# Local attention in eight array tiles, with values made behind the weighing

## The diff under test

Keys and values lose their zero blocks. Each head of a pair is a matmul of its own, on the 64 partitions of its own: row tile h, column tile w, 64 columns, into bank h. That makes 64 matmuls for scores and 64 for weighing on eight array tiles. Scores come first in a tile, weighing after the queries' and keys' projections, V0 and V1 behind the weighing. The wait for the staged values stands ahead of the masks. ScalarE copies values and keys in one instruction for all 128 partitions. VectorE scales the outputs after rotating queries, and W is added ahead of the gated products.

```diff
-        k_t = sb("k_t", [P, 2, GROUPS, 2 * KEYS])
-        values = sb("values", [P, 2, 4, 2, GROUPS, DH])
+        k_t = sb("k_t", [P, 2, GROUPS, KEYS + WIN])
+        values = sb("values", [P, 2, 4, GROUPS, DH])
...
-        ORDER = [[V0, V1, Q0, Q1, O0, O1, QT0, QT1, K0, K1, KT0, KT1, PT0, PT1, W],
...
+        FLOW = [[M0, M1, Q0, Q1, K0, K1, E0, E1, V0, V1, QT0, QT1, KT0, KT1, O0, O1, PT0, PT1, W],
+                [M0, M1, Q0, Q1, K0, K1, E0, E1, V0, V1, QT0, QT1, KT0, KT1, O0, O1, PT0, PT1, CENTER, W, VAR],
+                [M0, M1, Q0, Q1, K0, K1, E0, E1, V0, V1, QT0, QT1, KT0, KT1, SPREAD, O0, O1, PT0, PT1, W, G0, U0, G1, U1, G2, U2],
+                [M0, M1, Q0, Q1, K0, K1, E0, E1, V0, V1, QT0, QT1, KT0, KT1, DOWN, O0, O1, PT0, PT1, W]]
+        ORDER = [[v for v in flow if v not in HEADS] for flow in FLOW]
+        BANK = {M0: 0, M1: 1, Q0: 4, Q1: 5, K0: 2, K1: 3, E0: 6, E1: 7, V0: 0, V1: 1, QT0: 4, QT1: 5, KT0: 0, KT1: 1, O0: 4, O1: 5,
+                PT0: 6, PT1: 7, W: 0}
...
+        ACT_ORDER = [[V0, Q0, V1, Q1, QT0, QT1, KT0, KT1, O0, O1, PT0, K0, PT1, K1],
...
-                for g in range(half * HALF, (half + 1) * HALF):
-                    at = (g % HALF) * P
+                for g in range(GROUPS):
                     for w in range(4):
-                        keys = k_t[:, p, g, :].rearrange("p (h k) -> p h k", k=KEYS)[:, :, WIN * w:WIN * w + DH]
-                        mm = pe.matmul(score(half)[windows[w], at:at + P], q_t[:, p, g, windows[w]], keys, start=False, stop=(g % HALF == HALF - 1))
+                        for h in range(2):
+                            mm = pe.matmul(score(h)[windows[w], g * DH:(g + 1) * DH], q_t[rows[h], p, g, windows[w]],
+                                           k_t[rows[h], p, g, WIN * w:WIN * w + DH], start=False, stop=(g == GROUPS - 1))
...
+                            mm = pe.matmul(weighed_bank(h)[windows[w], g * DH:(g + 1) * DH], probs_t[rows[h], g, windows[w]],
+                                           values[rows[h], p, w, g, :], start=True, stop=True)
...
                         for v in (M0, M1):
                             bank_free(g, q, v)
+                        pe.wait_ge(keys_staged, 32 * (n + 1))
+                        pe.wait_ge(values_staged, 128 * (n + 1))
+                        pe.wait_ge(act_took, count("act", g - (q == 0), (q - 1) % 4, KT1))
                         put_masks(4 * in_batch(u) + q)
-                        pe.wait_ge(act_took, count("act", g - (q == 0), (q - 1) % 4, PT1))
-                        pe.wait_ge(values_staged, 128 * (n + 1))
-                        for v in (E0, E1):
+                        make_scores(p)
+                        for v in FLOW[q]:
+                            bank = BANKS[q][v]
+                            if v == E0:
+                                weigh((n_in_layer(u, q) - 1) % VALUES)
...
-                    act.activation(values[0:DH, slot, window, 0, :, :], by_head(src)[0:DH], ACT.Copy)
-                    dst, src, func = values[DH:P, slot, window, 1, :, :], by_head(src)[DH:P], ACT.Copy
+                    dst, src, func = values[:, slot if values_slot is None else values_slot, window, :, :], by_head(src), ACT.Copy
...
-                    take_outs(n)
-                    for half in range(2):
-                        shift(half, n)
...
                     for v in (Q0, Q1):
                         rope(v, n + 2, 4 * in_batch(u) + q + 2, bank[v], at(v))
+                    take_outs(n, 1 - q % 2)
```

More of the change, by code:

```diff
@@ L1404, in local_stack @@
         q_t = sb("q_t", [P, 2, GROUPS, P])
-        k_t = sb("k_t", [P, 2, GROUPS, 2 * KEYS])
-        values = sb("values", [P, 2, 4, 2, GROUPS, DH])
-        neg_max, sums, inverse = sb("neg_max", [P, H]), sb("sums", [P, H]), sb("inverse", [P, H])
-        probs, probs_t = sb("probs", [P, S]), sb("probs_t", [P, GROUPS, P])
-        outs, outs_t = sb("outs", [P, S]), sb("outs_t", [P, 8, P])
+        k_t = sb("k_t", [P, 2, GROUPS, KEYS + WIN])
+        values = sb("values", [P, 2, 4, GROUPS, DH])
+        neg_max, sums, inverse = sb("neg_max", [P, 2, GROUPS]), sb("sums", [P, 2, GROUPS]), sb("inverse", [P, 2, 2, GROUPS])
+        probs, probs_t = sb("probs", [P, GROUPS, 2, DH]), sb("probs_t", [P, GROUPS, P])
+        outs, outs_t = sb("outs", [P, GROUPS, 2, DH]), sb("outs_t", [P, 8, P])
         x_chunk, xn, sq, xc = sb("x_chunk", [P, CH]), sb("xn", [P, CH]), sb("sq", [P, CH]), sb("xc", [P, CH])
@@ L1424, in local_stack @@
         LOADS = 2
+        VALUES = 2
         MADE_CREDIT = 2
@@ new lines, in local_stack @@
+        ORDER = [[v for v in flow if v not in HEADS] for flow in FLOW]
+        BANK = {M0: 0, M1: 1, Q0: 4, Q1: 5, K0: 2, K1: 3, E0: 6, E1: 7, V0: 0, V1: 1, QT0: 4, QT1: 5, KT0: 0, KT1: 1, O0: 4, O1: 5,
+                PT0: 6, PT1: 7, W: 0}
+        BANKS = [BANK, {**BANK, CENTER: 4, VAR: 1},
+                 {**BANK, SPREAD: 4, O0: 5, O1: 0, W: 1, G0: 4, U0: 5, G1: 2, U1: 6, G2: 7, U2: 3},
+                 {**BANK, DOWN: 4, O0: 5, O1: 0, W: 1}]
+        ACT_ORDER = [[V0, Q0, V1, Q1, QT0, QT1, KT0, KT1, O0, O1, PT0, K0, PT1, K1],
+                     [V0, Q0, V1, Q1, QT0, QT1, KT0, KT1, O0, O1, PT0, K0, PT1, CENTER, K1],
+                     [V0, Q0, V1, Q1, QT0, QT1, KT0, KT1, O0, O1, PT0, K0, PT1, K1, G0, G1, G2],
+                     [V0, Q0, V1, Q1, QT0, QT1, KT0, KT1, O0, O1, PT0, K0, PT1, K1]]
@@ L1449, in local_stack @@
+        EXP_AT, BIAS_AT = [V0, V0], PT0
         DVE_ORDER = [[Q0, Q1, K0, K1, W],
                      [Q0, Q1, K0, K1, W, VAR],
-                     [Q0, Q1, SPREAD, K0, K1, U0, U1, U2, W],
+                     [Q0, Q1, SPREAD, K0, K1, W, U0, U1, U2],
                      [Q0, Q1, K0, K1, DOWN, W]]
@@ L1457, in local_stack @@
         LAST = [O0, O1, W, CENTER, VAR, SPREAD, G0, U0, G1, U1, G2, U2, DOWN]
-        LAST_BANK = {E0: 2, E1: 3, O0: 4, O1: 5, W: 6, CENTER: 7, VAR: 0, SPREAD: 1, G0: 2, U0: 3, G1: 4, U1: 5, G2: 6, U2: 7, DOWN: 0}
+        LAST_BANK = {E0: 6, E1: 7, O0: 4, O1: 5, W: 2, CENTER: 3, VAR: 0, SPREAD: 1, G0: 2, U0: 3, G1: 4, U1: 5, G2: 6, U2: 7, DOWN: 0}
         TAKERS = {"unit": ORDER, "act": ACT_ORDER, "dve": DVE_ORDER}
@@ L1470, in count, with n_in_layer @@
             return start + PER_GROUP[kind] * g + sum(len(orders[v]) for v in range(q)) + orders[q].index(u) + 1
+        def n_in_layer(u, q):
+            return 4 * u + q
         def taken_by(u):
@@ L1476, in bank_before @@
         def bank_before(q, u):
-            here = HEADS + ORDER[q]
-            for back, r, units in ((0, q, here[:here.index(u)]),) + tuple(
-                    (int(q - d < 0), (q - d) % 4, HEADS + ORDER[(q - d) % 4]) for d in range(1, 4)):
+            for back, r, units in ((0, q, FLOW[q][:FLOW[q].index(u)]),) + tuple(
+                    (int(q - d < 0), (q - d) % 4, FLOW[(q - d) % 4]) for d in range(1, 4)):
                 for old in reversed(units):
@@ L1494, in wrapped @@
             return (u + by) % NCH
-        score = lambda half: psum[:, half, :]
-        weighed_bank = lambda half: psum[:, 2 + half, :]
+        score = lambda h: psum[:, h, :]
+        weighed_bank = lambda h: psum[:, 6 + h, :]
+        rows = [slice(0, DH), slice(DH, P)]
         windows = [slice(WIN * w, WIN * w + WIN) for w in range(4)]
@@ L1553, in stage_keys @@
                 for h in range(2):
-                    rows = slice(h * DH, (h + 1) * DH)
-                    sp.dma_start(k_t[rows, 1 - p, :, h * KEYS:h * KEYS + WIN], k_t[rows, p, :, bass.ds(h * KEYS + P + ends * (1 - 2 * h) * KEYS, WIN)]).then_inc(keys_staged, 16)
+                    sp.dma_start(k_t[rows[h], 1 - p, :, 0:WIN], k_t[rows[h], p, :, bass.ds(P + ends * WIN, WIN)]).then_inc(keys_staged, 16)
             def stage_values(to):
@@ L1560, in stage_values @@
                     low, high = slice(h * DH, h * DH + WIN), slice(h * DH + WIN, (h + 1) * DH)
[L1561 to L1564, removed]
+                    sp.dma_start(values[low, to, 0, :, :], values[high, (to - 1) % VALUES, 3, :, :]).then_inc(values_staged, 16)
+                    sp.dma_start(values[high, to, 0, :, :], values[low, to, 1, :, :]).then_inc(values_staged, 16)
+                    sp.dma_start(values[low, to, 2, :, :], values[high, to, 1, :, :]).then_inc(values_staged, 16)
+                    sp.dma_start(values[high, to, 2, :, :], values[low, to, 3, :, :]).then_inc(values_staged, 16)
             def group(l, u, first=False, last=False):
@@ L1574, in group @@
                     sp.wait_ge(act_took, count("act", g, q, V1))
-                    stage_values(1 - p)
+                    stage_values((4 * u + q + 1) % VALUES)
                     if q == 2 and last:
@@ L1659, in turn_unit, with turn_pairs @@
                 mm.then_inc(unit, 1)
+            def turn_pairs(src, bank):
+                for m in range(4):
+                    mm = pe.transpose(psum[:, bank, m * P:(m + 1) * P], src[:, m, :, :].rearrange("p h d -> p (h d)"), consts["ident"])
```

(112 more changed lines are left out.)

12 lines of the change are left out of this document (removed).

## The program it belongs to

```python
for i in range(6):
    x = attn_layer(shift_tokens(x), Wqkv[i], q_scale[i], k_scale[i], Wo[i]) + x
    x = ffn_layer(shift_tokens(x), ln_g[i], ln_b[i], W1[i], b1[i], W2[i], b2[i]) + x

# attn_layer: 16 heads of 64; q and k are normalised, scaled and rotated
# local_attention: windows of w = 32 queries, each over its own and the previous window
bk2, bv2 = look(bk), look(bv)                       # 64 keys and values for each window
sim = jnp.einsum('bhwie,bhwje->bhwij', bq, bk2) * 8.0
sim = jnp.where(mask, -jnp.finfo(sim.dtype).max, sim)
out = jnp.einsum('bhwij,bhwje->bhwie', jax.nn.softmax(sim, -1), bv2)
```

## Where the time went without the edit

| what | value |
| --- | --- |
| time, median of 3 runs | 7323.25 us (7322.42 to 7333.04) |
| the profiled execution: its own time, its span | 7323.65 us, 7321.9 us |
| granted TensorE clock, mean | 0.973 |
| PE, DVE, ACT, POOL busy in 5000 to 5200 us | 187.5, 157.1, 137.1, 151.8 us |
| V0 and V1, start to the next unit's start | 1.87 us a tile |
| queries' and keys' projections, start to next start | 1.82 and 1.72 us a tile |
| median time of a copy of values from issue to landing | 2.0 us |
| ACT copies of values and of keys (64 x 512) | 583 to 592 ns each, four of each a tile |
| feed-forward's projections in q = 2 | six, 0.86 us from one to the next |

### Its profile

The page is one execution under the profiler, slowest core; times in us unless marked ns, Lnnn a source line. Parts: engine busy times, 40 slices in busy tenths (PEclk is TensorE's granted clock), DMA queues, the critical chain, the costliest instruction groups (busy, mean ns, idle before and its releaser), DMA issues. The chain is left out here.

```text
span 7321.9 us, 158672 instructions
## 1 busy us (share of the span) xinstructions
PE 6728.4 (92%) x55494; PEld 3927.1 (54%) x55494; DVE 4934.4 (67%) x10360; ACT 4003.5 (55%) x7175; POOL 3192.8 (44%) x1555
## 2 busy tenths in 40 slices
PE   7999999989989989999699999999999999999998
PEld 3444444444444444444366666666666666666665
DVE  5666666666633346555477777777777777777776
ACT  3454445544523324444466666666666666666665
POOL 1101110111000001111477777777777777777775
PEclk9999999999989979999799999999999999999999
DMA  0000000000000000000112222222222222122122
GB/s 33 4 1 1 4 1 1 4 1 1 1 24 0 0 9 1 1 1 1 41 44 46 59 50 44 44 65 44 44 62 46 45 60 50 43 44 66 43 46 56
DMA packets 334456, 206.79 MB, mean 28 GB/s; under 512 B 240521, under 2 KB 268849, under 8 KB 333249
## 3 DMA queue, kind: packets, MB, share of 16 engines
q1 hardware_dynamic: 333632, 196.17, 11.3%
HBM read 39.70 MB, written 2.10 MB: 6 GB/s over the span
## 5 line engine op out<-in xcount | busy, mean ns | idle before, releaser
L1617 POOL TENSOR_TENSOR D_roped<-D_by_cos,D_by_sin 128x1024 f32<-128x1024 f32 x388 | 919.7, 2370 | 845.9 <-DVE D_by_sin L1927 845.9
L1619 POOL TENSOR_TENSOR D_rnorm<-D_norm_c,const_minus_half 128x16 f32<-128x16 f32 x388 | 1134.8, 2925 | 0.0
L488 DVE TENSOR_REDUCE A_att_part_max<-A_psum 128x1 f32<-128x512 f32 x1024 | 660.7, 686 | 192.2 <-PE A_psum L372 192.0
L1623 POOL TENSOR_TENSOR D_roped<-D_roped,D_rnorm 128x1024 f32<-128x1024 f32 x388 | 738.4, 1903 | 55.7
L1878 ACT ACTIVATE D_probs<-D_probs 128x512 f32<-128x512 f32 x384 | 241.8, 630 | 939.1 <-DVE D_probs L1953 934.3
L478 POOL TENSOR_TENSOR A_att_inverse_wide<-A_att_inverse,A_att_one 128x512 f32<-128x512 f32 x64 | 66.6, 1040 | 1529.6 <-DVE A_att_inverse L499 1529.6
L381 PEld LDWEIGHTS A_psum<-const_ident,A_att_probs 128*128 128x128 f32 x4096 | 442.2, 142 | 428.9 <-issue 258.5
L1932 DVE TENSOR_REDUCE D_norm<-D_square 128x8 f32<-128x512 f32 x776 | 527.8, 680 | 210.7 <-ACT D_square L1864 210.7
L449 ACT ACTIVATE A_att_probs_t<-A_psum 128x512 f32<-128x512 f32 x512 | 305.0, 596 | 579.5 <-PE A_psum L381 579.5
L446 ACT ACTIVATE A_att_probs<-A_psum,A_att_neg_max 128x1024 f32<-128x1024 f32 x512 | 566.1, 1110 | 93.0 <-DVE A_att_neg_max L493 93.0
L1864 ACT ACTIVATE D_square<-D_psum 128x512 f32<-128x512 f32 x776 | 467.3, 602 | 269.2 <-DVE D_by_sin L1927 219.8
(11 more groups left out here) (262 smaller groups left out, 13806.7 us busy)
## 6 DMA issues: line engine op xcount, KB each, us to landing
D_values<-D_values SPq DMA_DIRECT2D x1544, 64.0 KB, 2.0
D_k_t<-D_k_t SPq DMA_DIRECT2D x386, 64.0 KB, 2.3
D_x_chunk<-D_xb SPq DMA_DIRECT2D x98, 128.0 KB, 2.6
D_x_tile<-D_xa SPq DMA_DIRECT2D x390, 32.0 KB, 1.9
D_table<-local_rotary SPq DMA_DIRECT2D x14, 640.0 KB, 6.3
B_w<-gated_w SPq DMA_DIRECT2D x2, 2048.0 KB, 10.6
D_q_w<-local_qkv SPq DMA_DIRECT2D x7, 512.0 KB, 3.6
D_k_w<-local_qkv SPq DMA_DIRECT2D x7, 512.0 KB, 5.3
```

Of the source, the lines that this page charges most:

```text
L488: dve.tensor_reduce(self.part_max[:, h, c:c + 1], self.scores[h][:, c * CH:(c + 1) * CH], AX.X, ALU.max).then_inc(self.part_maxed, 1)
L1617: pool.tensor_tensor(roped[:, which, :], by_cos[:, which, :], by_sin[:, which, :], ALU.add).then_inc(cos_sin_added, 1)
L1619: pool.tensor_tensor(rnorm[:, which, :], norm2_c[:, which, :], consts["minus_half"][:, 0:H], ALU.pow).then_inc(rnorm_made, 1)
L1623: pool.tensor_tensor(heads, heads, rnorm[:, which, :].unsqueeze(2).to_broadcast([P, H, DH]), ALU.mult).then_inc(qk_normed, 1)
```

## Forecast, written ahead of the run

It took the chain through the staging copies to bound the last stage's plain tiles. Four tiles sum to 3 x 0.4 - 2.1 = -0.9 us, times 48 groups about -40 us, giving 7285 us, range 7180 to 7410.

## Timing with the edit

Run time went up by 3.9%.

| kernel | time, us | ratio to the kernel before |
| --- | --- | --- |
| before | 7322.84, median of 4 (7320.97 to 7333.04) | 1 |
| changed | 7614.19, median of 4 (7600.18 to 7620.63) | 1.039 (95%: 1.037 to 1.041) |

The change makes the kernel slower by 291 us, which is outside the predicted range. The profiled execution of the changed kernel took 7620.63 us and its span is 7618.9 us. From the page of the changed kernel: the busy time of each engine, and the granted clock in 40 slices.

What follows compares the result with a forecast made beforehand.

Steps and rivals of the forecast that it cites:

- Staging as the bound of a tile: Plain tile of the last stage: 6.4 us from scores to V1's end, 9.6 copies, then masks and scores: 17.8 us.
- 0.4 more than before: Plain tile of the last stage: its period would grow by 0.4 us, from 17.4 to 17.8 us.
- Scores and weighing in bursts of 1.0 us each: TensorE, last stage: eight array tiles with 64 columns each need about 1.0 us a burst, instead of 1.77 and 1.86.
- way to the other side: Short matmuls bound by issue or weight loads: bursts stay at 1.4 us, each tile gains 0.8 us, near 7400 us; slower 0.34.
- VectorE's own chain, without its former waits, ends before the staging does: VectorE in a tile of the last stage: its work would finish before the staging copies; no size given.
- The tile with the feed-forward's six projections: Feed-forward tile of the last stage: six projections hide the staging, so it alone shortens, from 22.7 to about 20.6 us.
- What the array tiles are worth: Scores and weighing on TensorE, last stage: eight array tiles would free about 1.6 us of TensorE a tile.

## Review

### Why the prediction was wrong

The change made the kernel slower by 291 us (7322.84 to 7614.19, ratio 1.039, 1.037 to 1.041), where 7285 us, a gain of about 40, was predicted. **The main cause is two waits ahead of the next tile's masks, the matmuls that open a tile on TensorE, with the fall of TensorE's clock that came with the idle time.** One wait is for the staged copies of values, whose last projection V1 now ends 6.9 us behind the scores instead of 1.9. The other is for VectorE's addition of the output projection W, because the masks now share PSUM banks with W. With both taken away, by moving the wait to the projection before the weighing and W to other banks, the changed kernel took 7211.05 us, 112 us less than the kernel before the change, with the same bursts and the same late values. With the staging wait alone moved it took 7434.79 us, with the banks alone 7547.38 us.

The prediction gave each of the three tiles without the feed-forward's six projections 17.8 us and the one with them 20.6 us. The medians over the stack are 19.5, 19.7, 22.1 and 20.0 us in the tiles' order, so all four were too low, by 1.7, 1.9, 1.5 and 2.2 us.

*Staging as the bound of a tile: right for two tiles of four, its size was not.* The prediction counted 6.4 us from the scores to the end of V1, 9.6 us of copies, then masks and scores, and got 17.8 us. The trace has 6.9 and 9.4 us, so the copies were priced well. The scores took 1.41 us instead of 1.0, and weighing, inside the 6.9, as much. The two tiles that waited for the copies took 18.2 and 18.4 us at best; the first of them took 18.2 us in the median where its queries' projections ran at full clock, and 20.1 where they did not.

*"0.4 more than before": read from one tile.* The period of 17.4 us that the prediction started from is that of a group's fourth tile, which carries the feed-forward's last projection (DOWN). The first took 16.5 us before, the second 17.6, and the third, with the six projections, 23.4 and not 22.7. The sum of four, 74.9 us, comes out the same, by luck, so this did not move the forecast.

*Scores and weighing in bursts of 1.0 us each: mis-sized.* They measured 1.41 us at full clock, from 1.77 and 1.86 before. The prediction scaled by columns; with half the columns a burst still took 1.22 us, so that by a straight line through the two about three quarters of it (1.41 less twice 0.18) go by the number of instructions. The Trainium skill, in TensorEngine Tiling (Array Packing), section Instruction Overhead, says that a matmul with a free dimension of 1 has the latency of one of 60, and advises against tiling that splits a dimension which is already small; the trace agrees in kind, since halving 64 columns saved 0.18 of 1.41 us. The prediction's way to the other side, 1.4 us a burst and a time near 7400 us, was thus true in its premise, and the time ended another 214 us above it.

*"VectorE's own chain, without its former waits, ends before the staging does": this step failed.* It gave no sum for this chain and left out that ScalarE now empties the transposed outputs (O0, O1) and the first transposed probabilities (PT0) before it squares the keys, which VectorE needs next. In the tile with DOWN VectorE waited 2.67 us for that square, W was added late, and the masks waited 2.01 us for it. Median periods of this tile went from 17.4 to 20.0 us, and were 18.9 with W in another bank. That ScalarE's order is behind it is read from the trace; no run changed it. In the first two tiles of a group this chain did end ahead of the staging, but not far: once the staging wait was gone, the starts behind them waited 1.3 and 0.9 us for VectorE (medians), instead of 3.0 and 1.4 us for the copies.

*The clock: left out.* The prediction took TensorE's clock as constant. Behind some of the idle stretches of 1.4 to 3 us ahead of the masks it fell to 1.2 GHz, and scores with queries' projections took 4.90 instead of 3.23 us, on the very chain that leads to the next staging. 71 of 191 tiles show it, none before. Over the stack TensorE ran at 1.2 GHz for 333 us, against 25 before; half of the difference, about 150 of the 291 us, is an estimate of what this can have cost. It fell to 72 us with both waits out of the way, so the clock follows from the waits here, but no run isolates its share. Moving the staging wait alone brought 179 us: shorter waits explain about 114 of them, and the clock between the remaining 65 and 118.

*The tile with the feed-forward's six projections: right in sign.* It fell from 23.4 to 22.1 us where 20.6 were predicted. With the staging wait moved, where fewer tiles were slowed by the clock, it took 20.9 us.

*What the array tiles are worth* depends on the order. Put alone into the old order, where both bursts touch, they made the kernel take 7758.19 us: TensorE stood still for about 2 us a tile, mostly inside the second burst, and each such wait over 1 us ended 2.2 to 3.2 us after the start of a packet of instructions. With the projections in between, as in the change, the standstill was all but gone. The prediction had not seen that the separation matters: that it escaped this loss was luck.

### What to carry to other kernels

When work moves later in a software pipeline, look at where its consumer's wait stands, and at every other wait at that point: here the two were worth 179 and 67 us alone, and 403 together. A wait belongs directly ahead of its first reader, and a buffer that starts the next round should not be last held by a unit at the end of the slowest engine's program. Price short matmuls by their count once they are short, and do not put two bursts of 128 weight loads and matmuls back to back without looking for waits with no name. Such a wait can be told from others by the packets of the instruction queue: in this case each ended 2.2 to 3.6 us after one had started.

### What the runs showed of the hardware

- Pairs of a float32 weight load and matmul on eight 64x32 array tiles came at 9.5 ns each with 32 columns and 11 ns with 64 (1.22 and 1.41 us for 128), so that a burst on eight tiles with 64 columns took 0.36 and 0.45 us less than one on four tiles with 128, not half the time.
- 256 such pairs in one go made TensorE stand still for about 2 us a tile, up to 5.7, with no engine or copy that it waited for; with half the columns in the second burst it was 118.7 us in 1200 instead of 112.1, and with 3.6 us of long matmuls between the bursts 6.1. All 456 such waits over 1 us in the two kernels of the old order ended 2.2 to 3.4 us after the start of a 16 KB packet on the instruction queue. The Trainium skill, in Runtime: NRT & Kernel Launch, section Instruction fetch mechanics, describes instructions as refilled in blocks by a DMA queue of the sequencer's own and mostly hidden. The traces agree on the blocks (193 more packets of 16 KB for 49280 more instructions, about 255 for each) but not on the hiding: here it cost 394 us over the stack.
- An idle stretch of 2.66 us, in which the clock was still 1.00, was followed by 5.4 us at a mean of 0.68 (1.00 is 2.4 GHz). Such a fall did not come each time: it slowed the queries' projections in 30 of 48 tiles behind 3.0 us of idle time (median), in 20 of 48 behind 2.0, and in 21 of 48 behind 1.4; in the kernel before, behind 1.5 us, in none of 48.
- With half the columns in every burst, and the same idle times, 92 of 191 tiles were slowed instead of 71, and the granted clock over the stack was 0.94 instead of 0.96. That is one run.
